# A decoder block with routed experts: KAN chunks cut between the rows' low parts, first KAN rows and two weight units loaded in the last MLP turns, last KAN round written out

## The chip, the cores and the metric

The kernel runs on one core of a Trainium2 chip. The metric is the time of one execution on the device in microseconds (us), here the median of three runs, 2323.81 us. The core has five engines that work side by side and meet through semaphores: TensorE (PE: matmul; PEld: its weight load), VectorE (DVE), ScalarE (ACT), GpSimd (POOL) and SyncE (SP), which here issues nearly all transfers. Sixteen DMA engines carry them out.

## The reference, cut

`x` is (4, 512, 256), 2048 rows of 256. Ahead of the part that matters here stand a self-attention and a cross-attention block.

```python
logits = x @ gate_W                                   # 8 experts
probs = softmax(logits); rw, sel = top_k(probs, 2); rw = rw / rw.sum(-1, keepdims=True)
w_full = sum(one_hot(sel, 8) * rw[..., None], axis=1)
h = gelu(einsum('th,ehf->etf', x, mlp_W1) + mlp_b1)   # experts 0 to 3: MLP, 256 -> 1024 -> 256
mlp_out = einsum('etf,efh->eth', h, mlp_W2) + mlp_b2
basis = lambda h: 1 - tanh((h[..., None] - grid) * 0.5) ** 2          # 8 grid points
h0 = layernorm(x, kan_ln_g0, kan_ln_b0)               # experts 4 to 7: KAN, 256*8 -> 512, 512*8 -> 256
z = einsum('eti,eio->eto', basis(h0), kan_sl_W0) + kan_sl_b0
h1 = layernorm(z, kan_ln_g1, kan_ln_b1)
kan_out = einsum('eti,eio->eto', basis(h1), kan_sl_W1) + kan_sl_b1
out = x + einsum('eth,te->th', concatenate([mlp_out, kan_out]), w_full)
```

## The kernel before

Every matrix product is done with operands split into a high and a low part (`float32r`), three products for one. Each stage is one block of the program: every engine has its own list of instructions, carries it out in order, and waits where a semaphore says so; between blocks all engines meet. The order is written out by hand in the code of each engine; there is no scheduler. A queue is the order of one engine's list: SyncE issues transfers one after another, and one that waits holds those behind it.

**MLP (`mlp_experts`).** The four MLP experts run over all rows, in 16 turns: expert e, batch b of 512 rows, turn 4e + b. A turn is 8 slices f of the hidden width: `up` (L1464), GELU on ScalarE (L1522), a split on VectorE (L1551, L1553), `down` two slices later (L1476). Turns 0 to 3 (expert 0) also route the rows: they transpose the normed rows, ScalarE writes the high part and the full value, and GpSimd writes the low part (`router.low_part`, L1040). TensorE waits for the low part of batch b before its first product of turn b. Expert weights come in raw (`m_raw`) and are split by GpSimd (`split_weights`, L1431, L1433). In turn 4, `Dispatch` finds each row's place in the lists of the KAN experts, and GpSimd sends the rows to DRAM (`listed`).

**KAN weights.** They are split once, as chunks of 128 x 512, and stored to DRAM. Chunks 16 to 31 of each expert are cut during the MLP (`KanSplit`): SyncE fetches a raw chunk (L1309, four rooms), GpSimd cuts it (L1340 high, L1343 low, two rooms), SyncE stores both parts (L1316). A cut waits for its raw chunk and for the stores of the cut two before. GpSimd's list is: `split_weights(0)` with the low part of batch 0 in it, the low parts of batches 1, 2, 3, sixteen cuts, `split_weights(1)`, a send, sixteen cuts, and so on.

**KAN (`kan_experts`).** The listed rows are worked through in 19 rounds of 256 rows, each with the weights of one expert: a first layer of 4 units (24 products of 128x512 each) and a second layer of 8 units (24 products of 128x256 each). TensorE's order is first layer of round r, second layer of round r - 1. In round r, SyncE fetches the weights of a unit as soon as the same unit of the round before is used, and the next rows (`take`) once the present ones are read. ScalarE makes tanh and square, VectorE the high and low part of the basis (L1886, L1889; three rooms). VectorE also writes out the first layer's sum (`evacuate`, L1918), norms it (`layer_norm`, L1927 to L1935), applies gain and shift (L1898 for the first layer, L1908 for the second), and writes the second layer's result times the row's share (`output`, L1956); GpSimd adds it to the rows in DRAM by an indirect transfer (`scatter`, L1762). `pass_on` (L1945 to L1950) hands on the rows' numbers and shares and waits until the scatter before is done. Rounds 2 to 18 are one loop; the second layer of round 18 stands behind it.

## Time and profile before

| | |
|---|---|
| median of 3 runs | 2323.81 us (2317.84 to 2324.31) |
| profiled execution: time, span | 2321.04 us, 2319.2 us |
| TensorE busy, weight load busy | 2069.6 us (89%), 1624.0 us (70%) |
| VectorE, ScalarE, GpSimd busy | 1461.6, 1126.5, 678.5 us |
| mean granted clock of TensorE | 0.956 |
| DMA | 465.76 MB, 201 GB/s over the span |

The attention blocks take the first 920 us of the span, the MLP the time to about 1374 us, KAN the rest. Times are microseconds from the span's start. A row of the timeline names what ended the idle time ahead of it in brackets, with its length. The granted clock is a share of the full 2.4 GHz: 0.50 is the lower level of 1.2 GHz.

### The profile page before, as it was taken

To read this page: it belongs to the slowest core of one execution; us is meant where nothing else is said; L and a number is where in the kernel's file an instruction comes from. 1 tells how busy PE (TensorE), PEld (TensorE's weight loads), DVE (VectorE), ACT (ScalarE), POOL (GpSimd) and SP (SyncE) were. 2 spreads that over 40 slices of the span, in tenths; PEclk is the share of its full clock that TensorE was granted. 3 is DMA by queue.
4 is the path that set the end of the run, shared out by engine and by line. 5 is a ranking of instruction groups with operands and counts; after the bars stand their busy time and mean duration, and the time that the engine had idled before them with its cause. 6 is when DMAs were issued, how large, how long until landed. Compare 5 with 4: busy or idle time off the path is not lost. (4 is left out here: it accounts for less than half of the span.)

```text
span 2319.2 us, 38451 instructions
## 1 busy us (share of the span) xinstructions
PE 2069.6 (89%) x12304; PEld 1624.0 (70%) x12304; DVE 1461.6 (63%) x2948; ACT 1126.5 (49%) x1608; POOL 678.5 (29%) x660
## 2 busy tenths in 40 slices
PE   2898989579999997786999978899999999999995
PEld 1555555345555554675888867798889888988895
DVE  8665666545565654476666644667676767676774
ACT  2675666346565653321222223555465546554652
POOL 3465554533131310407787710000000010001001
PEclk9999999779999998798999989999999999999997
DMA  3343434210000000806547549999899999998962
GB/s 95 108 140 120 163 109 164 82 46 23 7 27 1 0 1 22 247 0 213 169 155 223 162 159 424 384 377 373 345 388 380 375 351 383 384 376 348 386 258 65
DMA packets 161501, 465.76 MB, mean 201 GB/s; under 512 B 23875, under 2 KB 95810, under 8 KB 132112
## 3 DMA queue, kind: packets, MB, share of 16 engines
q1 hardware_dynamic: 154416, 457.69, 52.5%
q0 software_dynamic: 7008, 7.18, 1.7%
q8 instruction: 32, 0.52, 0.1%
q14 instruction: 45, 0.37, 0.1%
HBM read 379.39 MB, written 87.56 MB: 201 GB/s over the span
## 5 line engine op out<-in xcount | busy, mean ns | idle before, releaser
L1815 PE MATMUL psum<-k_w,k_basis_h 128*128 128x256 f32 (+1 forms) x3648 | 814.0, 320 | 35.0 <-DVE k_basis_l L1889 35.0
L1815 PEld LDWEIGHTS psum<-k_w,k_basis_h 128*128 128x128 f32 x3648 | 599.5, 189 | 94.8 <-DVE k_basis_l L1889 17.3
L1815 PE MATMUL psum<-k_w,k_basis_l 128*128 128x256 f32 (+1 forms) x1824 | 580.5, 318 | 0.0
L1815 PEld LDWEIGHTS psum<-k_w,k_basis_l 128*128 128x128 f32 x1824 | 344.9, 189 | 28.2
L1784 ACT ACTIVATE k_square<-k_a,marks 128x1024 f32<-128x1024 f32 x152 | 173.8, 1144 | 384.8 <-DVE k_a L1908 300.8
L1762 POOL DMA_INDIRECT out<-k_Y,k_token x38 | 67.0, 1764 | 905.9 <-DVE k_Y L1956 813.9
L1889 DVE SCALAR_TENSOR_TENSOR k_basis_l<-k_square,k_basis_h 128x1024 fp32r<-128x1024 f32 x228 | 279.4, 1225 | 7.8
L831 DVE CUSTOM_DVE_ANT_0 psum<-psum,x_mask_bias 128x512 f32<-128x512 f32 x256 | 176.1, 703 | 144.7 <-PE psum L608 112.2
L1787 ACT ACTIVATE k_square<-k_square 128x1024 f32<-128x1024 f32 x228 | 242.1, 1062 | 7.3
L1522 ACT ACTIVATE m_hidden<-psum,m_b 128x512 f32<-128x512 f32 x128 | 88.2, 689 | 294.7 <-PE psum L1464 279.9
L834 DVE TENSOR_REDUCE s_neg_max<-psum 128x1 f32<-128x512 f32 x256 | 167.8, 686 | 92.5 <-PE psum L608 92.4
L1886 DVE TENSOR_SCALAR k_basis_h<-k_square 128x1024 fp32r<-128x1024 f32 x228 | 157.5, 691 | 92.5 <-ACT k_square L1787 83.7
L1551 DVE CAST m_hid_h<-m_hidden 128x512 fp32r<-128x512 f32 x128 | 82.0, 641 | 154.1 <-ACT m_hidden L1522 151.9
L1343 POOL TENSOR_TENSOR c_low<-c_raw,c_high 128x512 fp32r<-128x512 f32 x128 | 168.8, 1319 | 24.3 <-POOL c_high L1340 22.2
L739 ACT ACTIVATE x_probsT<-psum 128x512 f32<-128x512 f32 x256 | 143.0, 598 | 63.3 <-PE psum L623 60.7
L739 ACT ACTIVATE s_probsT<-psum 128x512 f32<-128x512 f32 x256 | 140.7, 599 | 50.2 <-PE psum L620 49.0
L1476 PE MATMUL psum<-m_w_h,m_hid_h 128*128 128x256 f32 x512 | 147.5, 288 | 6.3 <-DVE X L1561 4.3
L1476 PE MATMUL psum<-m_w_h,m_hid_l 128*128 128x256 f32 x512 | 145.8, 285 | 0.0
L1476 PE MATMUL psum<-m_w_l,m_hid_h 128*128 128x256 f32 x512 | 145.7, 285 | 0.0
L608 PE MATMUL psum<-x_KT,x_QT 128*128 128x512 f32 x256 | 121.2, 492 | 22.7 <-DVE x_neg_max L831 18.6
L1464 PE MATMUL psum<-hT_h,m_w_h 128*128 (+1 forms) x256 | 106.2, 415 | 27.0 <-POOL m_w_l L1433 15.1
L608 PE MATMUL psum<-s_KT,s_QT 128*128 128x512 f32 x256 | 111.3, 451 | 18.7 <-DVE s_neg_max L834 13.2
(319 smaller groups left out, 3679.2 us busy)
## 6 DMA issues: line engine op xcount, KB each, us to landing
k_w<-w_split SPq DMA_DIRECT2D x76, 2048.0 KB, 9.6
k_w<-w_split SPq DMA_DIRECT2D x152, 1024.0 KB, 8.4
c_raw<-in_kan_sl_W SPq DMA_DIRECT2D x128, 256.0 KB, 4.0
w_split<-c_high SPq DMA_DIRECT2D x128, 256.0 KB, 2.5
w_split<-c_low SPq DMA_DIRECT2D x128, 256.0 KB, 3.1
listed<-d_blank SPq DMA_DIRECT2D x1, 8712.0 KB, 32.9
k_taken<-listed SPq DMA_DIRECT2D x20, 264.0 KB, 2.8
x_mask<-in_mask SPq DMA_DIRECT2D x4, 1024.0 KB, 5.2
```

Of the source, the lines that this page charges most:

```text
L608: pe.matmul(psum[:, S_BANK + s % 2, :], QT[:, h // 2, t * P:(t + 1) * P], KT[:, h, :], start=True, stop=True).then_inc(scores_ready, 1)
L739: act.activation(probsT[:, t % 2, 2 * (u % 2) + i, :], psum[:, C_BANK + c % 3, :], ACT.Exp).then_inc(probs_ready, 1)
L831: ins = dve.tensor_tensor_reduce(out=bank, in0=bank, in1=mask_bias[:, s // 4, :], scale=-1.0, scalar=3e38, op0=ALU.add, op1=ALU.min, accum ...
L834: ins = dve.tensor_reduce(out, bank, AX_X, ALU.max, negate=True)
L1343: pool.tensor_tensor(low, raw, high.bitcast(F32), ALU.subtract).then_inc(self.low_ready, 1)
L1464: ins = pe.matmul(psum[:, f % UP_BANKS, :], lhsT, rhs, start=(i == 0), stop=(i == len(terms) - 1))
L1476: ins = pe.matmul(out, hid[:, f % 4, at], w[:, f, :],  start=(f == 0 and i == 0 and t % 2 == 0), stop=(f == FC - 1 and i == 2), skip_group ...
L1784: ins = act.activation(s, a1[:], ACT.Tanh, bias=const["grid"][:, u:u + 1])
L1787: act.activation(s, s, ACT.Square).then_inc(square_ready, 1)
L1815: ins = pe.matmul(o, x[:, r, q, at], w[:, part, q, :], start=(first and q == 0 and i == 0 and opens), stop=(last and q == 3 and i == 2), s ...
L1886: dve.tensor_scalar(basis_h[:, r], s, -1.0, None, ALU.add).then_inc(basis_high, 1)
L1889: dve.scalar_tensor_tensor(low, wide, 1.0, high.bitcast(F32), ALU.subtract, ALU.subtract).then_inc(basis_ready, 1)
```

## The change

The change has three parts. The four groups of four cuts of expert 0 stand one ahead of each of the low parts of batches 1, 2 and 3 and one behind the last. SyncE, at the end of its list for the MLP and ahead of the stores of X, fetches the rows of KAN round 0 and the first two units of its weights; for that, these tiles take the place that the MLP's raw weights and the chunks' rooms had (`FirstGroup`). In KAN, round 18 is taken out of the loop on TensorE and VectorE: the norm of its first layer is done among the bases of round 17's second layer, its transposes stand ahead of that layer's last unit, and what served a round 19 (a fetch of rows, transposes, an affine step) falls away.

```diff
+class FirstGroup:
+    AHEAD = 2
+    def __init__(self, nc, ctx):
+        with ExitStack() as before:
...
+            self.raw = sb("m_raw", [P, 2, FC, KC * P])
+            self.split_raw = sb("c1_raw", [P, KanSplit.RAW, CHUNK])
+            self.split_parts = sb("c1_high", [P, 2, CHUNK], F32R), sb("c1_low", [P, 2, CHUNK], F32R)
+        self.weights = [ctx.enter_context(nc.sbuf_tensor(f"first_w0_{u}", [P, 2, 4, F2], F32R)) for u in range(self.AHEAD)]
+        self.taken = ctx.enter_context(nc.sbuf_tensor("first_taken", [P, GT, ROW], F32))
...
+    def fetch(self, sp, table, store):
+        row = sp.value_load(table[0:1, 0, 0:1], min_val=0, max_val=SPARE)
+        sp.dma_start(self.taken[:], store.listed[bass.ds(row, GS), :].rearrange("(t p) d -> p t d", p=P)
+                     ).then_inc(self.taken_in, 16)
+        e = sp.value_load(table[0:1, 1, 0:1], min_val=0, max_val=E - 1)
+        for u in range(self.AHEAD):
+            sp.dma_start(self.weights[u][:].rearrange("p x q n -> p (x q n)").bitcast(F32),
+                         store.w0[bass.ds(e, 1), u].rearrange("o p m -> (o p) m")
+                         ).then_inc(self.w0_in[u], 16)
@@ mlp_experts, SyncE @@
                 split.settle(sp)
+                sp.wait_ge(w1_ready, E * FC)
+                sp.wait_ge(w2_ready, E * FC)
+                sp.wait_ge(dispatch.step, dispatch.STEPS)
+                sp.wait_ge(dispatch.sent, 2 * 16 * NT)
+                first.fetch(sp, table, store)
                 for batch in range(B):
@@ mlp_experts, GpSimd @@
                 for b in range(1, B):
+                    for n in range((b - 1) * split.each // B, b * split.each // B):
+                        split.cut(pool, 0, n)
                     router.low_part(pool, b)
-                for n in range(split.each):
+                for n in range((B - 1) * split.each // B, split.each):
                     split.cut(pool, 0, n)
@@ kan_experts, SyncE @@
-                take(0)
                 e = entry(1, 0, 0, E - 1)
-                for u in range(U0):
+                for u in range(first.AHEAD, U0):
                     fetch0(0, u, e)
                 body(1)
                 with sp.Fori(2, TURNS) as turn:
                     body(turn)
-                take(TURNS)
@@ kan_experts, TensorE @@
+                        if u == U1 - 2 and between is not None:
+                            h1_transposes(between)
...
-                with pe.Fori(2, TURNS) as turn:
+                with pe.Fori(2, TURNS - 1) as turn:
                     first_layer(turn)
                     second_layer(turn - 1)
-                h1_transposes(TURNS - 1)
+                first_layer(TURNS - 1)
+                second_layer(TURNS - 2, ahead=False, between=TURNS - 1)
                 second_layer(TURNS - 1, ahead=False)
@@ kan_experts, VectorE @@
                         if u == 1:
                             evacuate(turn, expert(turn))
-                        if u == 4:
+                        if u == 2 and last:
+                            layer_norm(turn)
+                        if u == 4 and not last:
                             h0_affine(turn + 1, expert(turn + 1))
...
-                with dve.Fori(2, TURNS) as turn:
+                with dve.Fori(2, TURNS - 1) as turn:
                     body(turn)
+                body(TURNS - 1, last=True)
+                h1_affine(TURNS - 1, expert(TURNS - 1))
                 output(TURNS - 2)
-                layer_norm(TURNS - 1)
-                pass_on(TURNS - 1, last=True)
-                h1_affine(TURNS - 1, expert(TURNS - 1))
                 for u in range(U1):
                     basis(unit1(TURNS - 1, u), u, room1(TURNS - 1, u))
+                    if u == U1 // 2:
+                        pass_on(TURNS - 1, last=True)
                 output(TURNS - 1)
```

GpSimd, from the end of `split_weights(0)` on, before the change. `hT_l` is the low part of a batch, `c_high` and `c_low` are the parts of a chunk; the last bracket names the semaphores waited for (`c_raw_in` a raw chunk, `c_kept` the stores of a room).

```order
L1433 TENSOR_TENSOR m_w_l<-m_raw,m_w_h 128x256 [waits m_high_ready]
L1040 TENSOR_TENSOR hT_l<-r_hT,hT_h 128x2x512 [waits r_high_ready,r_hT_ready] x3
L1340 TENSOR_SCALAR c_high<-c_raw 128x512 [waits c_raw_in0,c_kept0]
L1343 TENSOR_TENSOR c_low<-c_raw,c_high 128x512 [waits c_high_ready]
L1340 TENSOR_SCALAR c_high<-c_raw 128x512 [waits c_raw_in1,c_kept1]
```

The same place on GpSimd with the change (line numbers of the changed kernel):

```order
L1475 TENSOR_TENSOR m_w_l<-m_raw,m_w_h 128x256 [waits m_high_ready]
L1377 TENSOR_SCALAR c_high<-c_raw 128x512 [waits c_raw_in0,c_kept0]
L1380 TENSOR_TENSOR c_low<-c_raw,c_high 128x512 [waits c_high_ready]
L1377 TENSOR_SCALAR c_high<-c_raw 128x512 [waits c_raw_in1,c_kept1]
L1380 TENSOR_TENSOR c_low<-c_raw,c_high 128x512 [waits c_high_ready]
L1377 TENSOR_SCALAR c_high<-c_raw 128x512 [waits c_raw_in2,c_kept0]
L1380 TENSOR_TENSOR c_low<-c_raw,c_high 128x512 [waits c_high_ready]
L1377 TENSOR_SCALAR c_high<-c_raw 128x512 [waits c_raw_in3,c_kept1]
L1380 TENSOR_TENSOR c_low<-c_raw,c_high 128x512 [waits c_high_ready]
L1071 TENSOR_TENSOR hT_l<-r_hT,hT_h 128x2x512 [waits r_high_ready,r_hT_ready]
```

Four cuts stand ahead of the low part of batch 1, and so ahead of those of batches 2 and 3.

VectorE before the change, at the end of the KAN loop and behind it: the last basis of a second layer, then the result `k_Y` and the norm's first step on `k_Z`.

```order
L1886 TENSOR_SCALAR k_basis_h<-k_square 128x1024 [waits k_unit_used,k_square_ready]
L1889 SCALAR_TENSOR_TENSOR k_basis_l<-k_square,k_basis_h 128x1024 [waits k_basis_high]
L1985 REGISTER_ALU
L1985 COMPARE_AND_BRANCH
L1956 TENSOR_SCALAR k_Y<-psum,k_share 128x256 [waits k_meta_step,k_unit_used]
L1956 TENSOR_SCALAR k_Y<-psum,k_share 128x256
L1927 BN_STATS k_stats<-k_Z 128x6 [waits k_z_out]
```

VectorE with the change, in the round that is written out: the first layer's sum is written to `k_Z`, one basis of the second layer follows, then the norm.

```order
L1966 ISA [waits k_h1T_psum,k_unit_used]
L1966 SCALAR_TENSOR_TENSOR k_Z<-psum,k_bias 128x512 x2
L1934 TENSOR_SCALAR k_basis_h<-k_square 128x1024 [waits k_unit_used,k_square_ready]
L1937 SCALAR_TENSOR_TENSOR k_basis_l<-k_square,k_basis_h 128x1024 [waits k_basis_high]
L1975 BN_STATS k_stats<-k_Z 128x6 [waits k_z_out]
```

The norm of the last group moved from behind the loop to between two bases of the second layer before it.

TensorE before the change: the last products of the loop, then the transposes of `k_Z` and the last second layer.

```order
L1815 MATMUL psum<-k_w,k_basis_l 128x256
L1866 REGISTER_ALU
L1866 COMPARE_AND_BRANCH
L1837 MATMUL psum<-ident,k_Z 128x128 [waits k_a1_ready,k_z_normed]
L1837 MATMUL psum<-ident,k_Z 128x128 x7
L1815 MATMUL psum<-k_w,k_basis_h 128x256 [waits k_basis_ready,k_w1_in0,k_y_ready]
```

TensorE with the change: the same transposes.

```order
L1860 MATMUL psum<-k_w,k_basis_l 128x256
L1882 MATMUL psum<-ident,k_Z 128x128 [waits k_a1_ready,k_z_normed]
L1882 MATMUL psum<-ident,k_Z 128x128 x7
L1860 MATMUL psum<-k_w,k_basis_h 128x256 [waits k_basis_ready,k_w1_in7]
L1860 MATMUL psum<-k_w,k_basis_h 128x256
```

They moved ahead of the last unit (`k_w1_in7`) of the second-last second layer.

## Rows read from the trace of the kernel before

**Rows 1.** Busy time by stretch: engines, PE clock, DMA share, GB/s.

```profile
core 0: us, PE busy (x) PEld busy (x) DVE busy (x) ACT busy (x) POOL busy (x), PEclk, DMA share, GB/s
...
1092.00:1096.00 4.00, 4.00 (x14) 3.42 (x14) 0.61 (x2) 0.69 (x1) 3.68 (x7) 0.50 0.26 92
...
1373.80:1500.00 126.20, 99.72 (x511) 83.91 (x511) 63.32 (x117) 50.24 (x58) 3.20 (x2) 0.88 0.95 388
...
2265.80:2319.20 53.40, 26.00 (x201) 25.40 (x200) 24.22 (x47) 17.27 (x16) 6.23 (x4) 0.77 0.16 43
```

**Rows 2.** Timeline, TensorE in the MLP: start, us, instruction, [idle before <-releaser].

```profile
973.17 0.49 PE L1464 MATMUL psum<-hT_h,m_w_h 128*128 x1 [1.91 <-POOL hT_l L1040]
...
1008.93 0.50 PE L1464 MATMUL psum<-hT_h,m_w_h 128*128 x1 [0.48 <-POOL hT_l L1040]
...
1037.29 1.09 PE L990 MATMUL psum<-ident,r_Hn 128*128 128x128 f32 x8 [2.46 <-DVE r_Hn L1069]
1043.04 0.50 PE L1464 MATMUL psum<-hT_h,m_w_h 128*128 128x512 f32 x1 [0.29 <-POOL hT_l L1040]
...
1091.67 0.79 PE L1464 MATMUL psum<-hT_h,m_w_h 128*128 128x512 f32 x1 [15.13 <-POOL m_w_l L1433]
```

**Rows 3.** Timeline, GpSimd in the MLP's first turns.

```profile
970.58 2.35 POOL L1040 TENSOR_TENSOR hT_l<-r_hT,hT_h 128x1024 fp32r<-128x1024 f32 x1 [16.36 <-ACT r_hT L1020]
...
1040.60 2.38 POOL L1040 TENSOR_TENSOR hT_l<-r_hT,hT_h 128x1024 fp32r<-128x1024 f32 x1 [31.91 <-ACT r_hT L1020]
1042.95 0.79 POOL L1340 TENSOR_SCALAR c_high<-c_raw 128x512 fp32r<-128x512 f32 x1
...
1053.11 1.27 POOL L1343 TENSOR_TENSOR c_low<-c_raw,c_high 128x512 fp32r<-128x512 f32 x1 [0.18 <-POOL c_high L1340]
...
1090.41 0.41 POOL L1431 TENSOR_SCALAR m_w_h<-m_raw 128x256 fp32r<-128x256 f32 x1
```

**Rows 4.** Timeline, SyncE: the first raw chunks.

```profile
964.27 1.38 SPq L1309 DMA_DIRECT2D c_raw<-in_kan_sl_W  x3
...
971.31 1.44 SPq L1309 DMA_DIRECT2D c_raw<-in_kan_sl_W  x1
```

**Rows 5.** The tile c_raw from 960 to 975 us: these four transfers.

```profile
DMA to landing us min/median/max: 5.7/5.9/6.3
```

**Rows 6.** The page's part 6, DMA issues: count, KB each, median us to landing.

```profile
w_split<-c_low SPq DMA_DIRECT2D x128, 256.0 KB, 3.1
```

**Rows 7.** Timeline from the MLP's end to KAN's first transposes.

```profile
1375.63 0.37 SPq L1414 DMA_DIRECT2D out<-X  x1
1377.97 0.41 SPq L1713 DMA_DIRECT2D k_taken<-listed  x1
...
1380.81 1.12 PE L1826 MATMUL psum<-ident,k_taken 128*128 128x128 f32 x4 [6.99 <-DMA k_taken<-listed]
```

**Rows 8.** Timeline, KAN's third and fourth round: VectorE's wait for the scatter, TensorE.

```profile
1490.11 0.17 DVE L1945 CAST k_token<-k_meta 128x2 uint32<-128x2 f32 x1 [12.68 <-DMA out<-k_Y,k_token]
...
1492.68 1.22 PE L1815 MATMUL psum<-k_w,k_basis_h 128*128 128x512 f32 x2 [6.73 <-DVE k_basis_l L1889]
...
1537.20 0.17 DVE L1945 CAST k_token<-k_meta 128x2 uint32<-128x2 f32 x1 [5.38 <-DMA out<-k_Y,k_token]
```

**Rows 9.** Timeline, VectorE in the last two second layers.

```profile
2244.28 0.68 DVE L1886 TENSOR_SCALAR k_basis_h<-k_square 128x1024 fp32r<-128x1024 f32 x1
2245.00 1.22 DVE L1889 SCALAR_TENSOR_TENSOR k_basis_l<-k_square,k_basis_h 128x1024 fp32r<-128x1024 f32 x1
...
2277.21 1.90 DVE L1908 TENSOR_SCALAR k_a<-psum,k_affine 128x256 f32<-128x256 f32 x4 [0.91 <-DVE k_share L1946]
...
2288.59 0.69 DVE L1886 TENSOR_SCALAR k_basis_h<-k_square 128x1024 fp32r<-128x1024 f32 x1 [0.96 <-PE psum L1815]
...
2307.55 0.87 DVE L1956 TENSOR_SCALAR k_Y<-psum,k_share 128x256 f32<-128x256 f32 x2 [6.13 <-PE psum L1815]
```

**Rows 10.** Timeline, TensorE around the last second layer.

```profile
2272.48 1.97 PE L1837 MATMUL psum<-ident,k_Z 128*128 128x128 f32 x8 [6.65 <-DVE k_Z L1935]
...
2283.51 0.76 PE L1815 MATMUL psum<-k_w,k_basis_h 128*128 128x256 f32 x2 [9.06 <-DVE k_basis_l L1889]
```

More of the change, by code:

```diff
@@ L924, in experts, with sb @@
             dispatch = Dispatch(nc, inner, psum, const, dram, rows, router, table, store)
-            split = KanSplit(nc, inner, "c1", const, dram, store, 16, CHUNKS - 16, const["split"], E * 16)
-            mlp_experts(nc, X, psum, const, dram, share, hT_h, hT_l, router, dispatch, split, early, store, summed_in)
-        kan_experts(nc, psum, const, early, table, store, summed_in)
+            split = KanSplit(nc, inner, "c1", const, dram, store, 16, CHUNKS - 16, const["split"], E * 16, first)
+            mlp_experts(nc, X, psum, const, dram, share, hT_h, hT_l, router, dispatch, split, early, first, table, store, summed_in)
+        kan_experts(nc, psum, const, early, first, table, store, summed_in)
 R_BANK = 6
+class FirstGroup:
+    AHEAD = 2
+    def __init__(self, nc, ctx):
+        with ExitStack() as before:
+            def sb(name, shape, dt=F32):
+                return before.enter_context(nc.sbuf_tensor(name, shape, dt))
+            self.raw = sb("m_raw", [P, 2, FC, KC * P])
[3 more added lines that the diff above has]
+        self.taken = ctx.enter_context(nc.sbuf_tensor("first_taken", [P, GT, ROW], F32))
+        self.w0_in = [ctx.enter_context(nc.semaphore(f"first_w0_in{u}")) for u in range(self.AHEAD)]
+        self.taken_in = ctx.enter_context(nc.semaphore("first_taken_in"))
+    def fetch(self, sp, table, store):
[7 more added lines that the diff above has]
+                         ).then_inc(self.w0_in[u], 16)
 class Router:
@@ L1277, with __init__ @@
     RAW = 4
-    def __init__(self, nc, ctx, name, const, dram, store, first, each, signals, done=0):
+    def __init__(self, nc, ctx, name, const, dram, store, first, each, signals, done=0, rooms=None):
         def sb(what, depth, dt=F32):
@@ L1284, in __init__ @@
         self.const, self.dram, self.store, self.first, self.each = const, dram, store, first, each
-        self.raw, self.high, self.low = sb("raw", self.RAW), sb("high", 2, F32R), sb("low", 2, F32R)
+        if rooms is None:
+            self.raw, self.high, self.low = sb("raw", self.RAW), sb("high", 2, F32R), sb("low", 2, F32R)
+        else:
+            self.raw, (self.high, self.low) = rooms.split_raw, rooms.split_parts
         self.raw_in, self.kept, self.high_ready, self.low_ready = signals
@@ L1343, in cut, with mlp_experts @@
         pool.tensor_tensor(low, raw, high.bitcast(F32), ALU.subtract).then_inc(self.low_ready, 1)
-def mlp_experts(nc, X, psum, const, dram, share, hT_h, hT_l, router, dispatch, split, early, store, summed_in):
+def mlp_experts(nc, X, psum, const, dram, share, hT_h, hT_l, router, dispatch, split, early, first, table, store, summed_in):
     TURNS = E * B
@@ L1368, in mlp_experts @@
         w2_h, w2_l = sb("w2_h", [P, FC, D], F32R), sb("w2_l", [P, FC, D], F32R)
-        raw = sb("raw", [P, 2, FC, CH])
+        raw = first.raw
         b1 = sb("b1", [P, E, FC])
@@ L1637, with kan_experts @@
 ROOMS = 3
-def kan_experts(nc, psum, const, early, table, store, summed_in):
+def kan_experts(nc, psum, const, early, first, table, store, summed_in):
     TURNS = GROUPS
@@ L1679, in sem @@
             return ctx.enter_context(nc.semaphore(f"k_{name}"))
-        w0, w1 = sb("w0", [P, U0, 2, 4, F2], F32R), sb("w1", [P, U1, 2, 4, D], F32R)
-        taken = sb("taken", [P, GT, ROW])
+        w0_rest, w1 = sb("w0", [P, U0 - first.AHEAD, 2, 4, F2], F32R), sb("w1", [P, U1, 2, 4, D], F32R)
+        w0 = [first.weights[u][:] if u < first.AHEAD else w0_rest[:, u - first.AHEAD] for u in range(U0)]
+        taken = first.taken
         a0, a1 = sb("a0", [P, KC, GS]), sb("a1", [P, C2, GS])
@@ L1957, in output, with body @@
                                           ALU.mult).then_inc(y_ready, 1)
-                def body(turn, second=False):
+                def body(turn, second=False, last=False):
                     for u in range(U0):
```

17 lines of the change are left out of this document (11 added, 6 removed).

## The prediction

> **What bounds the kernel now.** I read the table by stretch first, then TensorE's idle times, then for each long idle the engine that ended it. TensorE is busy for 99.72 of the 126.2 us in which the KAN part starts and for 26.00 of the last 53.4 us [rows 1]. Outside these stretches it hardly waits, and nothing that the change touches can be won there. In the MLP it stands 15.13 us at 1091.67, where expert 1 starts (the fifth turn, turn 4), for GpSimd's split weights [rows 2]. GpSimd got to them late: it idles 31.91 us and 16.36 us ahead of low parts, and cuts its sixteen KAN chunks only after the last of these, from 1042.95 on; the first weights follow at 1090.41 [rows 3]. At the KAN start TensorE waits 6.99 us for the rows [rows 7], in KAN's third round 6.73 us for bases that stand behind a VectorE wait for a scatter [rows 8], and ahead of the last second layer 6.65 and 9.06 us [rows 10].
>
> **Part 1, the cuts.** Two things happen, with opposite signs.
> (a) The stall at 1091.67 goes. Four cuts stay behind the last low part instead of sixteen; at the pace of [rows 3] (1042.95 to the end of the fourth cut at 1054.38, 11.4 us) they are done long before TensorE gets there, and GpSimd then splits as fast as TensorE frees the weights. That gives 15.1 us. After it TensorE also ran at a granted clock of 0.50, the lower level of 1.2 GHz, for at least 4 us [rows 1], about 2 us of work lost, which come back; VectorE's ranking work in that turn then meets a faster TensorE, for which I give back 0.6 us (an estimate). Together -16.5 us, bounds -13 and -17.5. What is late next: nothing within 8 us, GpSimd's later sends and cuts start earlier than now.
> (b) Four cuts now stand ahead of the low part of batch 1, and turn 1 waits for exactly that low part: TensorE already idles 1.91 us for it at 973.17 [rows 2]. GpSimd is idle for 16.36 us before 970.58, but it has nothing to cut then: SyncE issues the first raw chunks at 964.27 [rows 4] and they land 5.7 us later at the earliest [rows 5], at 970.0. So the whole group lies on the path. At the pace of before, 11.4 us, the low part starts at 981.4 instead of 970.58: +10.9 us. The third and fourth cut must wait until the stores of the first two have landed (two rooms); SyncE issues these only after 972.75, behind the fourth raw chunk, issued at 971.31 [rows 4] and landing 6.3 us later [rows 5], at 977.6, while expert 1's weights are still coming in. With a store's 3.1 us [rows 6] the third cut starts near 979 rather than 976.5. I take +12.5. Ends: four cuts without any store wait, 4 x (0.79 + 0.18 + 1.27) = 9.0 [rows 3], give +8.5; a store trip of 4 us from 977.6 for each of the two rooms in turn gives +15.
> By the Trainium skill (DMA: Bandwidth & Descriptors, section "Queues, rings and completion order") descriptors of one issuer's ring are taken in ring order, so the stores would have to wait for the weights and the fourth chunk ahead of them. The pace of before alone would give +10.9, ring order about +13; the landing of the fourth chunk, slower than the median, leans to the latter.
> The groups ahead of the low parts of batches 2 and 3 fit into idle times of 31.91 us and more [rows 3], so they cost nothing on GpSimd. They do run under VectorE. Turn 3 with most of the cuts under it took 1091.67 - 15.13 - 1043.04 = 33.5 us; turn 2 took 34.1 [rows 2], of which 2.46 + 1.09 belong to transposes that turn 3 lacks, so cuts cost some 3 us per dozen. Eight go into turns 1 and 2, eight or more leave turn 3: I take 0, bounds -2 and +3.
> MLP in all: -16.5 + 12.5 = -4.0 us.
>
> **Part 2, the early fetch.** The three transfers are issued by SyncE behind the last chunk stores and ahead of the X stores, when the waits put ahead of them have long been met; they queue nothing that is needed soon, since the last X store follows VectorE's last addition (issued at 1375.63 [rows 7]). TensorE can then transpose as soon as the KAN block opens. That is before SyncE's first KAN issue at 1377.97, which follows a table read, and after 1376.0, where the last X store is issued: against 1380.81 the gain lies between 2.8 and 4.8 us; a block needs some time to open, and I take -3.4. Everything up to the end of round 0 shifts with it; the two units fetched early were not what TensorE waited for.
> The stall at 1492.68 is VectorE's wait of 12.68 us for the scatter at 1490.11, against 5.38 us one round later [rows 8]: the scatter runs beside a backlog of weights (DMA share 0.95 over this stretch [rows 1]). Two units less are to be loaded (4.2 MB, 11 us at the stretch's 388 GB/s [rows 1]). But the next unit goes into a room that TensorE must have used first, so I estimate that DMA idles 5 to 6 of these 11 us, and TensorE itself is 3.4 us earlier: against TensorE the backlog ends only 2 to 3 us sooner. I take -2, bounds 0 and -8 (the stall and its slow restart gone).
>
> **Part 3, the last round.** Now the time from TensorE's end of the second-last second layer (2272.48 - 6.65 = 2265.83 [rows 10]) to the last product (2307.5 [rows 9]) is 41.7 us: idle, transposes, idle, a first unit of 5.0 us (2283.51 to 2288.55 [rows 9, 10]) and seven of 2.71. In the new order the norm of the last group stands between bases 2 and 3 of the second-last layer. In the present times: basis 2 ends at 2245.00 + 1.22 = 2246.2 [rows 9], the norm takes 5.8 (6.65 less the 0.87 of a Y write [rows 9, 10]), the next basis 1.95: 2254.0. TensorE, which began the layer some 1.3 us before the basis that starts at 2244.28, has three units and dries out at 2251.1: a new idle of 2.9. Five units and the transposes follow, 13.6 + 1.0, to 2268.6; the transposes end one unit before. From VectorE's affine step to the first product is 2283.51 - 2277.21 = 6.3 us [rows 9, 10], so the last layer starts at 2265.9 + 0.2 + 6.3 = 2272.4 after 3.8 us of idle, and ends 8 x 2.71 later, at 2294.1: -13.4. The output of the second-last round is done in these 3.8 us; its scatter has until the fifth basis, some 11 us. If an idle of 2.9 or 3.8 lets the clock fall, a unit takes 5.0 once: 2.3 us each. I count one: -11.3, bounds -8.8 and -13.4. The code written out has to be fetched as well; nothing in the rows prices that, I put 0 to 1 us into the bounds.
>
> **Sum** against the profiled run's own 2321.04: -4.0 - 3.4 - 2 - 11.3 = -20.7, 2300.3 us. That run lies 2.8 us below the median, inside the runs' 2317.84 to 2324.31; half of this added, I say 2302.
>
> **Rivals.**
> *The cuts cost turn 1 nothing.* For: the 16.36 us of idle in front of the low part. Against: the chunks land when it ends. Then -33: 2289. Chance 0.11.
> *The scatter stall goes wholly*, as two units less empty the queue in time. For: 11 us of transfers saved against a wait only 7.3 us over the next round's. Against: the room that must be free first. 2296. Chance 0.12.
> *GpSimd slows VectorE in turns 1 and 2.* For: the 3 us per dozen above; turn 2 already waits 2.46 us for VectorE [rows 2]. The eight cuts then cost 3 us with nothing back in turn 3, and the early fetch gives its lower end: 2306. Chance 0.12. The Trainium skill (SBUF — State Buffer, section "Who interferes with whom") has a lock on a port pair that the two engines share, and the loser blocks for the whole instruction; turn 3's length bears out that there is a cost, not that it is the full one.
> *The change doesn't do what it says*: the group of cuts moves the stall of expert 1 to turn 1 in full (+15 or more), and the prefetch finds TensorE waiting for something else. Then -11 from the last round is all: 2310. Chance 0.06.
> *Slower.* One mechanism: a group of four cuts that takes longer than GpSimd's idle ahead of a low part. From about 33 us it eats the whole gain on turn 1 alone, and there the later groups come out from under their 31.91 us too; at 40 us: 40 + 2 x 8 in the low parts, less 16.5 + 16.7, is +23, 2344. For: store trips as long as the 12.68 us wait for a scatter [rows 8] would make such a group. Against: 11.4 us in [rows 3], and the weights that fill the queue are through after a few us. Chance 0.03.
>
> **How the numbers follow.** The forecast itself has 0.56 and a range of its own of 2296 to 2308 from the bounds, added as independent. The range that leaves out 2 in 10 is 2290 to 2311. A change of 0.3% (7 us) is about what a measurement of this kernel can tell from none: faster by more 0.92, within it 0.05, slower by more 0.03.
>
> **What would show it.** In the new profile: TensorE idle 13 to 16 us ahead of turn 1 with GpSimd's low part as releaser, and under 2 us where expert 1 starts; the first KAN transposes with no wait for rows and their first products 6.9 us later; one idle of 3 us in the second-last layer and one of 4 before the last, in place of 6.65 and 9.06. If the first idle is missing the time is near 2289; if it reappears at turns 2 and 3 I am wrong on the side of slower.

## The result, and the profile after

The changed kernel takes 2316.16 us (median of 20 runs, 2311.77 to 2320.91) against 2322.35 us for the kernel before (20 runs, 2315.26 to 2329.47). The ratio is 0.9979, interval 0.9972 to 0.9986: some 5 us faster, within the 0.3% that count as no change here. The forecast was 2302 us with 2290 to 2311 around it, so the time lies 14 us above the forecast and outside the range. The profiled execution of the changed kernel took 2317.67 us, with a span of 2315.8.

Almost every row that the prediction asked for is there. TensorE's long idles in the timeline of the changed kernel (start, us, instruction, idle before and what ended it):

```profile
941.17 0.80 PE L1508 MATMUL psum<-hT_h,m_w_h 128*128 128x512 f32 x1 [10.76 <-POOL hT_l L1071]
...
988.46 0.79 PE L1508 MATMUL psum<-hT_h,m_w_h 128*128 x1 [14.44 <-POOL hT_l L1071]
...
1078.43 0.60 PE L1035 MATMUL psum<-ident,r_shares 128*8 128x128 f32 x4 [2.10 <-DVE r_shares L1152]
...
1375.10 1.08 PE L1871 MATMUL psum<-ident,first_taken 128*128 128x128 f32 x4 [2.62 <-PEq L1418]
1382.43 1.19 PE L1860 MATMUL psum<-first_w,k_basis_h 128*128 128x512 f32 x2 [6.24 <-DVE k_basis_l L1937]
...
1485.81 1.22 PE L1860 MATMUL psum<-k_w,k_basis_h 128*128 128x512 f32 x2 [4.39 <-DVE k_basis_l L1937]
...
2258.65 0.59 PE L1860 MATMUL psum<-k_w,k_basis_h 128*128 128x256 f32 x2 [2.30 <-DVE k_basis_l L1937]
...
2279.26 0.71 PE L1860 MATMUL psum<-k_w,k_basis_h 128*128 128x256 f32 x2 [3.63 <-DVE k_basis_l L1937]
```

Turn 1 waits 14.44 us for the low part where it waited 1.91 [rows 2], and expert 1 starts without the 15.13 us. The first KAN transposes no longer wait for the rows but for the block to open (6.99 us before [rows 7], 2.62 now), round 2 waits 4.39 us instead of 6.73 [rows 8], and the end has idles of 2.30 and 3.63 in place of 6.65 and 9.06 [rows 10]. What the prediction had left out is the long stretch between. In each KAN round TensorE makes one short pause, ahead of the sixth second-layer unit; fifteen rounds lie between these two rows. Timeline of the kernel before:

```profile
1514.42 0.50 PE L1815 MATMUL psum<-k_w,k_basis_h 128*128 128x256 f32 x2 [0.38 <-DVE k_basis_l L1889]
...
2210.90 0.50 PE L1815 MATMUL psum<-k_w,k_basis_h 128*128 128x256 f32 x2 [0.38 <-DVE k_basis_l L1889]
```

and of the changed kernel:

```profile
1508.96 0.50 PE L1860 MATMUL psum<-k_w,k_basis_h 128*128 128x256 f32 x2 [0.25 <-DVE k_basis_l L1937]
...
2215.81 0.51 PE L1860 MATMUL psum<-k_w,k_basis_h 128*128 128x256 f32 x2 [0.25 <-DVE k_basis_l L1937]
```

Before: 696.48 us, 46.43 a round. After: 706.85 us, 47.12 a round. The changed kernel enters the stretch 5.5 us ahead and leaves it 4.9 us behind. It does not wait more in it (the pause is even shorter): the products themselves are slower. Groups by line with shapes kept apart, from 1560 to 2172 us, of the kernel before (count, busy us, mean ns of one, idle before):

```profile
L1815 PE MATMUL psum<-k_w,k_basis_h 128*128 128x256 f32 x1707 | 299.3, 280 | 5.3 <-DVE k_basis_l L1889 5.3
L1815 PE MATMUL psum<-k_w,k_basis_h 128*128 128x512 f32 x832 | 262.4, 396 | 0.0
```

and of the changed kernel:

```profile
L1860 PE MATMUL psum<-k_w,k_basis_h 128*128 128x256 f32 x1662 | 304.0, 285 | 3.5 <-DVE k_basis_l L1937 3.5
L1860 PE MATMUL psum<-first_w,k_basis_h 128*128 128x512 f32 x416 | 130.6, 394 | 0.0
L1860 PE MATMUL psum<-k_w,k_basis_h 128*128 128x512 f32 x416 | 129.5, 392 | 0.0
```

By these means a product of 256 columns has become 5 ns longer and one of 512 columns 2 to 4 ns shorter. The busy times of products overlap, though, so what a round loses is worked out from their starts. From one start to the next, over the same stretch of the two traces, it is 116.1 ns before and 121.2 ns after for 256 columns; for 512 columns it is 233.3 ns before, and after it 227.5 ns for k_w and 233.5 ns for first_w, the two units fetched early. A round has 192 products of 256 columns, and 48 of 512 columns on each of the two tiles: 192 x 5.1 - 48 x 5.8 = +0.70 us, which is the whole 0.69. In the timeline of the kernel before, the groups of three products follow each other every 0.34 us (in some rounds every 0.35 to 0.36),

```profile
1566.17 0.39 PE L1815 MATMUL psum<-k_w,k_basis_h 128*128 128x256 f32 x2
1566.40 0.28 PE L1815 MATMUL psum<-k_w,k_basis_l 128*128 128x256 f32 x1
1566.51 0.39 PE L1815 MATMUL psum<-k_w,k_basis_h 128*128 128x256 f32 x2
```

in the changed kernel every 0.36; here in its last units, with VectorE's next instruction below:

```profile
2299.18 0.40 PE L1860 MATMUL psum<-k_w,k_basis_h 128*128 128x256 f32 x2
2299.42 0.28 PE L1860 MATMUL psum<-k_w,k_basis_l 128*128 128x256 f32 x1
2299.54 0.40 PE L1860 MATMUL psum<-k_w,k_basis_h 128*128 128x256 f32 x2
...
2304.05 0.88 DVE L2004 TENSOR_SCALAR k_Y<-psum,k_share 128x256 f32<-128x256 f32 x2 [6.61 <-PE psum L1860]
```

The granted clock is 1.00 in this stretch in both kernels. VectorE is idle in these last rows (from 2304.05 - 6.61 = 2297.44 on), and so is everything else beside TensorE. Busy time from there to the last product (TensorE, weight load, VectorE, ScalarE, GpSimd, then clock, DMA share and GB/s):

```profile
2297.44:2303.70 6.26, 6.26 (x54) 6.26 (x54) 0.00 (x1) 0.00 (x0) 0.00 (x0) 1.00 0.00 0
```

The slow pace stays with no other engine at work and no transfer under way, so it is not work beside the products that slows them.

### The profile page after: what moved, and what is told of

The parts are those of the page before. It is cut to its first block and busy times, and to the rows that moved or that the text cites. A ratio compares the mean times of both kernels' runs of the same rounds, so it can differ in the third digit from the quotient of the medians.

```text
span 2315.8 us, 38350 instructions
## 1 busy us (share of the span) xinstructions
PE 2078.8 (90%) x12263; PEld 1638.3 (71%) x12300; DVE 1456.0 (63%) x2946; ACT 1125.8 (49%) x1608; POOL 681.1 (29%) x660
## 5 line engine op out<-in xcount | busy, mean ns | idle before, releaser
L1860 PE MATMUL psum<-k_w,k_basis_h 128*128 128x256 f32 (+1 forms) x3040 | 638.0, 308 | 14.9 <-DVE k_basis_l L1937 14.9
L1860 PEld LDWEIGHTS psum<-k_w,k_basis_h 128*128 128x128 f32 x3040 | 494.9, 192 | 47.1 <-DVE k_basis_l L1937 16.4
L1860 PE MATMUL psum<-k_w,k_basis_l 128*128 128x256 f32 (+1 forms) x1520 | 464.6, 306 | 0.0
L1860 PEld LDWEIGHTS psum<-k_w,k_basis_l 128*128 128x128 f32 x1520 | 292.1, 192 | 12.3
L1860 PE MATMUL psum<-first_w,k_basis_h 128*128 128x512 f32 x608 | 194.8, 402 | 12.7 <-DVE k_basis_l L1937 12.7
L1860 PEld LDWEIGHTS psum<-first_w,k_basis_h 128*128 128x128 f32 x608 | 115.0, 192 | 40.4 <-issue 13.3
## 6 DMA issues: line engine op xcount, KB each, us to landing
k_w<-w_split SPq DMA_DIRECT2D x38, 2048.0 KB, 10.4
```

What stands on the lines that cost most here:

```text
L1860: ins = pe.matmul(o, x[:, r, q, at], w[:, part, q, :], start=(first and q == 0 and i == 0 and opens), stop=(last and q == 3 and i == 2), s ...
```

## The experiments

The theory, called 'address' below: the pace depends on where the tiles lie. The changed kernel allocates the rows' tile (256 rows as 128 x 2 x 264 values of 4 bytes, 2112 bytes in each partition) ahead of k_w0 and k_w1, where it stood behind them; 2112 is 16 x 128 + 64, so both move by 64 against the bases, which stay. Rivals: 'code' (a loop of one turn less and a written-out round) and 'traffic' (weights that land at other times). Below, "distance" is the start address of a weight tile within its partition, in bytes, less that of k_basis_h, as a remainder by 256. In the kernel before it is 192 for all KAN weights (k_w1 begins at 108960, k_basis_h at 190944); in the changed kernel 0 for k_w1 and for the third and fourth first-layer units, 192 for the two of first_w.

**Weights back by 64.**

```diff
+        sb("pad0", [P, 16])
         w0_rest, w1 = sb("w0", [P, U0 - first.AHEAD, 2, 4, F2], F32R), sb("w1", [P, U1, 2, 4, D], F32R)
+        sb("pad1", [P, 16])
```

> The changed kernel with 64 bytes left free ahead of the KAN weights k_w0 and k_w1, and 64 behind them: both now begin at addresses with the remainder 32 by 128 within a partition, as in the kernel before (in the changed kernel 96, because first_taken's 2112 bytes lie ahead of them); nothing else moves. Theory 'address': TensorE's products read these weights at a pace that depends on where they begin; a unit of the second layer takes 2.72 to 2.83 us as before instead of 2.88, a KAN round about 46.4 instead of 47.1, fifteen rounds some 10 us less: about 2306 us, ratio to before 0.993 to 0.994. Rival 'code' (the written-out last round moves the loop and its fetching): 2.88 and 47.1 stay, 2316. Rival 'traffic' (weights arrive at other times beside the products): likewise 2316.

Measured: 2302.25 us, ratio 0.9913 (0.9894 to 0.9931). A round takes 46.16 us (from 1509.71 to 2202.12, 15 rounds):

```profile
L1862 PE MATMUL psum<-k_w,k_basis_h 128*128 128x256 f32 x1688 | 293.0, 278 | 5.2 <-DVE k_basis_l L1939 5.1
L1862 PE MATMUL psum<-first_w,k_basis_h 128*128 128x512 f32 x440 | 136.5, 391 | 0.0
```

128 bytes that nobody reads give 14 us. That is the forecast's 2302, and more than 'address' asked for: the products of first_w, whose distance is now 64 (the second 64 bytes move the bases too), are 3 ns shorter than in the changed kernel. So the kernel before is not only restored: a round is 0.27 us shorter than its 46.43, over 4 us in sixteen or seventeen rounds, for which the forecast had no term. That the time meets the 2302 is in part luck.

**The reverse, in the kernel before.**

```diff
-        w0, w1 = sb("w0", [P, U0, 2, 4, F2], F32R), sb("w1", [P, U1, 2, 4, D], F32R)
-        taken = sb("taken", [P, GT, ROW])
+        w0 = sb("w0", [P, U0, 2, 4, F2], F32R)
+        taken = sb("taken", [P, GT, ROW])
+        w1 = sb("w1", [P, U1, 2, 4, D], F32R)
```

> The kernel before with one allocation moved: the rows' tile k_taken (2112 bytes) between k_w0 and k_w1 instead of behind both, so that k_w1 begins with the remainder 96 by 128, at the very address that it has in the changed kernel; code, transfers and their order are unchanged. Theory 'address': second-layer units at 2.88 us instead of 2.72 to 2.83, a round 47.3 to 47.5 instead of 46.44 (the first layer keeps 0.70 per three products), 17 to 19 rounds: 13 to 18 us slower than before, 2336 to 2341. Rivals 'code' and 'traffic': no change from before, 2322.

Measured: 2333.8 us, ratio 1.0058 (1.0038 to 1.0079), a round 47.29 us (1512.68 to 2222.00).

```profile
L1816 PE MATMUL psum<-k_w,k_basis_h 128*128 128x256 f32 x1652 | 301.2, 284 | 3.3 <-DVE k_basis_l L1890 3.3
```

No instruction, no transfer and no order differs from the kernel before, and it is 0.6% slower. Code and traffic are out as causes. The time fell 2 us short of the range given, and the interval reaches into it.

**A place for each unit.** k_w1 as eight tiles, each 32 bytes further by 256 than the one before.

```diff
+        def placed(name, pad, shape):
+            if pad:
+                sb(f"pad_{name}", [P, pad])
+            return sb(name, shape, F32R)
+        w0_rest = [placed(f"w0_{u}", pad, [P, 2, 4, F2]) for u, pad in enumerate((8, 16))]
+        w1 = [placed(f"w1_{u}", pad, [P, 2, 4, D]) for u, pad in enumerate((48, 8, 8, 8, 8, 8, 8, 8))]
```

> The changed kernel with the KAN weights as single tiles, each at its own place: the eight second-layer units begin at remainders 0, 32, 64, 96, 128, 160, 192, 224 by 256, the third and fourth first-layer units at 0 and 64 by 128; the bases keep theirs. Theory 'address': the pace differs from unit to unit with the remainder, the units at 32 and 160 take 2.72 to 2.83 us, those at 96 and 224 2.88; 0 and 64 are open (2.6 to 2.9). Rivals 'code' and 'traffic': all eight alike, 2.88. If the pace is carried on from unit to unit (a phase, not an address), neighbours are alike whatever their remainder.

Measured: 2310.22 us in a single run, a round 46.97 us.

```profile
L1866 PE MATMUL psum<-k_w,k_basis_h 128*128 128x256 f32 x1672 | 300.5, 282 | 3.7 <-DVE k_basis_l L1943 3.6
```

From the starts in the round at 1584.51, the units at remainders 0, 32 and 64 (distances 32, 64, 96) take 2.80, 2.83 and 2.87 us, the last two (remainders 192 and 224, distances 224 and 0) 2.84 and 2.87. The unit at remainder 160, distance 192, comes to 2.73 when the 0.12 of its late first group is taken off. So the pace goes with the unit's place, and it takes more than the remainder by 128 to tell it: 32 and 160, alike in that, differ. Distance 192 is the fast one again, and 0 the slow one with 96.

**Distance or remainder.** The changed kernel with other pads: 64 bytes behind the weights only (shown); 32 ahead of them only; 32 ahead and 64 behind.

```diff
         w0_rest, w1 = sb("w0", [P, U0 - first.AHEAD, 2, 4, F2], F32R), sb("w1", [P, U1, 2, 4, D], F32R)
+        sb("pad1", [P, 16])
```

> The changed kernel with 64 bytes left free behind k_w1 only: the weights stay where the changed kernel has them (remainder 96 by 128), the bases move from remainder 96 to 32. Theory 'distance' (TensorE reads weights and bases at once, and what counts is how the two stand to each other, 64 apart by 128 is good, 0 is bad): second-layer units at 2.72 to 2.83 us, 2303 to 2308 us. Theory 'remainder' (the weights' own place counts): 2.88 us, 2316.

> The changed kernel with 32 bytes left free ahead of k_w0 and k_w1: weights and bases all begin at a multiple of 128 (distance 0, remainder 0). 'Distance': 2.88 us and 2316. 'Remainder': as the units at 0 of the run with single tiles, 2.80 to 2.84 us, 2308 to 2311; if whole multiples are the best place, under 2.72 us and under 2302.

> The changed kernel with 32 bytes ahead of the KAN weights and 64 behind them: weights at remainder 0, bases at 64 by 128 (distance 64, both at multiples of 64). 'Distance': 2.72 us, 2302. 'Remainder': the same as with 32 bytes ahead alone.

Measured, each in a single run: 2305.61, 2313.67 and 2304.67 us, rounds of 46.50, 47.11 and 46.59 us. The groups of the three, in this order:

```profile
L1861 PE MATMUL psum<-k_w,k_basis_h 128*128 128x256 f32 x1669 | 293.5, 280 | 4.8 <-DVE k_basis_l L1938 4.8
```

```profile
L1861 PE MATMUL psum<-k_w,k_basis_h 128*128 128x256 f32 x1663 | 304.3, 285 | 3.2 <-DVE k_basis_l L1938 3.2
```

```profile
L1862 PE MATMUL psum<-k_w,k_basis_h 128*128 128x256 f32 x1674 | 293.9, 280 | 4.6 <-DVE k_basis_l L1939 4.5
```

Distance wins. With weights and bases both at whole multiples of 128 the pace is the slow one (distance 0), and the weights at the changed kernel's own place are fast as soon as the bases move by 64. In the first and the third run first_w (distances 128 and 96) is no faster than the products of 512 columns before, 233 ns from start to start; these two price the distance of k_w alone, at some 11 us against the changed kernel.

**The bases alone.** In the runs so far that moved the bases, ScalarE's and VectorE's tiles moved along with them. Here 64 bytes lie ahead of both basis tiles (shown), or between the high and the low ones.

```diff
+        sb("pad0", [P, 16])
         basis_h, basis_l = sb("basis_h", [P, ROOMS, 4, GS], F32R), sb("basis_l", [P, ROOMS, 4, GS], F32R)
+        sb("pad1", [P, 48])
```

> The changed kernel with 64 bytes left free between k_square and k_basis_h, and 192 behind k_basis_l: only the two basis tiles move by 64; weights, k_a0, k_a1, k_square, and by 256 everything behind, stand as in the changed kernel. Theory 'TensorE's own two reads' (bases as stationary operand, weights as moving operand): second-layer units 2.72 to 2.83 us, rounds 46.2 to 46.6, 2304 to 2308. Rival 'VectorE's or ScalarE's tiles' (what they read and write beside the products): 2.88 and 47.1, 2316.

> The same 64 bytes between k_basis_h and k_basis_l, so that only the low bases move; in each group of three products the third has them as stationary operand. 'TensorE's own two reads': one of three weight loads stands well, so three products take between 0.345 and 0.355 us, a unit 2.76 to 2.84, rounds 46.4 to 46.9. Rival 'VectorE's or ScalarE's tiles': as in the run before. If only one pair decides (high bases against the weights, or low), it is 2.72 to 2.83 or 2.88 in full.

Measured, each in a single run: 2304.84 and 2313.55 us, rounds of 46.49 and 46.77 us.

```profile
L1862 PE MATMUL psum<-k_w,k_basis_h 128*128 128x256 f32 x1673 | 293.5, 280 | 5.0 <-DVE k_basis_l L1939 5.0
```

```profile
L1863 PE MATMUL psum<-k_w,k_basis_h 128*128 128x256 f32 x1689 | 303.6, 283 | 3.7 <-DVE k_basis_l L1940 3.7
```

Moving the two basis tiles and nothing else restores the fast pace; moving the low bases alone gives a pace between (units of 2.82 to 2.83 us). The distance that counts is the one between what TensorE loads as stationary operand (the bases) and what it streams (the weights). The pace between speaks for each load counting by itself.

**The three parts alone.** The kernel before with one part each; the second with the two 64-byte pads, so that k_w keeps its distance of 192 (first_w gets 64).

> The kernel before with the first part of the change alone (cuts in fours ahead of the low parts); no tile moves. Prediction's term: -4.0 us (expert 1's stall and its cold restart -16.5, turn 1 +12.5), 2318, ratio 0.998. Rival, by the changed kernel's rows: the waits come to about the same as before, 0 to -2.5 us.

> The kernel before with the second part of the change alone (early rows and two units), with 64 bytes ahead of and behind the KAN weights so that weights and bases stand to each other as before. Prediction's terms: -3.4 and -2, together -5.4 us, 2317, ratio 0.9977. If the distance between tiles is all that was missed, the same -5.4; the first-layer units of first_w, 0.69 instead of 0.70 in the run with the 64 bytes, give 2 to 3 us more: -8, 2314.

> The kernel before with the third part of the change alone (last round written out); no tile moves. Prediction's term: -11.3 us, bounds -8.8 and -13.4, 2311, ratio 0.995. Rival 'code' (the loop, now of one turn less, is fetched otherwise): rounds of 47 instead of 46.44, then the gain is lost and the ratio is 0.999 to 1.001.

| part | predicted | measured | ratio, interval |
|---|---|---|---|
| 1, cuts | -4.0 | -1.6 us | 0.9993 (0.9976 to 1.0010) |
| 2, early fetch | -5.4 | -10.9 us | 0.9953 (0.9938 to 0.9969) |
| 3, last round | -11.3 | -11.2 us | 0.9952 (0.9937 to 0.9967) |
| all, with the 128 bytes of pad | -20.7 | -20.2 us | 0.9913 (0.9894 to 0.9931) |

(Ratio less one, times 2323.6 us, the median before beside the first three, or 2322.34 beside the last.) Part 2 gives more than its terms because of a distance again: its rounds take 46.12 us where the kernel before needs 46.43, with first_w at 391 ns:

```profile
L1861 PE MATMUL psum<-first_w,k_basis_h 128*128 128x512 f32 x431 | 133.8, 391 | 0.0
```

Sixteen or seventeen rounds of 0.31 are 5 us, and the rest is near the 5.4. The same goes for the last row of the table: with the over 4 us of first_w taken off, it is some -16 us and not -20.2. The three single runs with k_w at 192 and first_w no faster than before (2305.61, 2304.67, and 2304.84 with the bases alone moved) lie 12.7, 13.7 and 15.8 us under the kernel before of their own series. In the last round with part 3 alone the two idles stand as forecast (2.9 and 3.8):

```profile
2256.63 0.77 PE L1814 MATMUL psum<-k_w,k_basis_h 128*128 128x256 f32 x2 [2.62 <-DVE k_basis_l L1891]
...
2276.91 0.77 PE L1814 MATMUL psum<-k_w,k_basis_h 128*128 128x256 f32 x2 [3.78 <-DVE k_basis_l L1891]
```

**No cut ahead of turn 1.** The changed kernel with its first sixteen cuts dealt 0, 6, 6 and 4.

```diff
-                    for n in range((b - 1) * split.each // B, b * split.each // B):
+                    for n in range((0, 0, 0, 6)[b], (0, 0, 6, 12)[b]):
```

> The changed kernel with its sixteen first cuts dealt otherwise: none ahead of the low part of batch 1, six each ahead of those of batches 2 and 3, four behind the last. Theory 'the group ahead of batch 1 is the whole loss of part 1': the wait of 14.4 us ahead of turn 1 falls to 2 or 3, nothing reappears at turns 2 and 3 (six cuts take 17 us there, idle time ahead of those low parts is over 21), expert 1 still starts without a stall: 12 us less than the changed kernel, 2304. Rival 'the waiting only moves' (GpSimd or VectorE late at turn 2 or at expert 1): under 5 us won, 2311 to 2316.

Measured: 2308.21 us, ratio 0.9948 (0.9933 to 0.9964), 8 us less than the changed kernel, not 12; in the two traces the MLP is 5.4 us of it. Timeline of its TensorE at turns 1, 2 and 3:

```profile
973.59 0.49 PE L1508 MATMUL psum<-hT_h,m_w_h 128*128 x1 [1.91 <-POOL hT_l L1071]
...
1012.71 0.50 PE L1508 MATMUL psum<-hT_h,m_w_h 128*128 x1 [1.99 <-POOL hT_l L1071]
...
1050.85 0.50 PE L1508 MATMUL psum<-hT_h,m_w_h 128*128 128x512 f32 x1 [1.79 <-POOL hT_l L1071]
```

The wait ahead of turn 1 is back at 1.91, and the turn starts 14.9 us earlier (2.6 of that it already had at turn 0). But turn 1 is longer. Busy time by stretch (TensorE, weight load, VectorE, ScalarE, GpSimd, then clock and DMA), turn 1 here

```profile
973.59:1012.71 39.12, 32.07 (x181) 27.21 (x181) 27.40 (x76) 11.58 (x21) 14.06 (x14) 0.91 0.49 147
```

and in the changed kernel:

```profile
988.46:1024.65 36.19, 31.96 (x180) 27.53 (x181) 21.75 (x74) 11.67 (x21) 9.81 (x10) 0.90 0.33 100
```

VectorE is busy 5.65 us more in it for two instructions more, and the turn takes 2.9 us more; turn 2 takes 38.1 against 34.6 (1024.65 to 1059.29). It is the splits of the hidden tile that grow: in this turn those during which GpSimd is idle take 0.42 us (high part) and 0.69 us (low part), those beside a GpSimd instruction up to 2.17 and 1.70 us. Six cuts in such a turn, under VectorE's own work, cost about 3 us, which hands 6.4 of the 12.3 us back. Both expectations are half right: the 12 us were there, and half of them only moved. In the changed kernel four cuts cost 0.4 (36.19 against 1008.93 - 973.17 = 35.76 [rows 2]).

**Both repairs, and a third.** The 128 bytes with the cuts dealt 0, 6, 6, 4; then (shown) the same cuts with distance 0 for all four first-layer units, where 512-column products had followed each other fastest, and 192 for k_w1.

```diff
+        sb("pad0", [P, 48])
+        w0_rest = sb("w0", [P, U0 - first.AHEAD, 2, 4, F2], F32R)
+        sb("pad1", [P, 48])
+        w1 = sb("w1", [P, U1, 2, 4, D], F32R)
+        sb("pad2", [P, 16])
```

> The 64 bytes ahead of and behind the KAN weights together with the cuts dealt 0, 6, 6 and 4. If the two losses are independent: 2302.3 (the 64 bytes alone) less the 7.9 us that the cuts alone gave against the changed kernel: 2294, ratio to before 0.988. If they share something (transfers of the MLP's end that the later start of KAN hid), half of that: 2298.

> The cuts dealt 0, 6, 6, 4, and the KAN tiles placed so that all first-layer weights begin at the same remainder by 256 as the bases (distance 0) and the second-layer weights 192 further by 256. Theory 'distance', read from the runs so far: at 0 three 512-column products take 0.68 us instead of 0.70, at 192 three 256-column products 0.34: a first-layer unit 5.44 to 5.46 us instead of 5.60, four units in each of 19 rounds 10 to 12 us less than the run with 64 bytes and these cuts: ratio to before 0.982 to 0.984, some 2280 us. If first-layer weights gain only where k_w0 lies and not where first_w lies (the tile, not the distance): 5 to 6 us less, 0.985. If distance matters only for 256 columns: no gain, 0.987.

Measured: 2290.05 us, ratio 0.9873 (0.9856 to 0.9889), and 2292.58 us, ratio 0.9864 (0.9839 to 0.9890). The first beats both kernels and adds up. The second misses its 0.982 to 0.984: it is not measurably better than the first (the intervals overlap) although its first_w products take 389 ns instead of 391 and its k_w ones 394 instead of 398. TensorE's waits from 1520 to 2210 us (total, times, longest), of the first and of the second:

```profile
PE psum L1862 <- DVE k_basis_l L1939: 5.9, 16, 0.4
```

```profile
PE psum L1864 <- DVE k_basis_l L1941: 9.6, 26, 0.9
```

A round is 46.28 us in the one and 46.25 in the other: 3.7 us of what the quicker first layer saves in fifteen rounds turns into waits for VectorE's bases. The rest of the missing gain is not settled.

## Why the prediction missed

**The failed step** is the sentence on the stretches between: "Outside these stretches it hardly waits, and nothing that the change touches can be won there." The change moved tiles that are read in every round, and 10 us were lost there. Part 2 was priced by its transfers alone; that it also puts the rows' tile ahead of the weights, and with it moves them against the bases, got no term, so the steady rounds went into the sum at nothing. They cost 15 x 0.69 = 10.4 us between the two rows shown, and the second-layer units ahead of and behind these rows are slow as well. With k_w's distance restored and first_w no faster than before, three single runs take 2304.67 to 2305.61 us: some 11 of the 14 us, and inside the forecast's range. The rest of the 14 is of the size of what the terms below were off by. Neither the rivals nor the bounds held such a case; the nearest, "the change doesn't do what it says" at 2310, has another mechanism.

**Part 1, stall and price right, small terms missing.** That the group ahead of turn 1 lies on the path was right, and so was its price: 14.44 - 1.91 = 12.5 us, the value taken. Turns 2 and 3 did not wait longer, as said. But MLP in all, from the transposes of turn 0 (927.27 before, 928.47 after) to TensorE's end (1380.81 - 6.99 = 1373.82 [rows 7], 1375.10 - 2.62 = 1372.48), went from 446.55 to 444.01 us: -2.5 instead of -4.0. Alone it measured -1.6, with both nothing and -4.0 inside the interval. The stall's own term held: from the start of turn 3 to expert 1's first product it was 1091.67 - 1043.04 = 48.6 us and is 1093.24 - 1059.29 = 33.9, and the 2 us of "work lost" at the lower clock came back. Windows of the changed kernel, the 4 us from expert 1's first product and those from turn 1's (the last three numbers are clock, DMA share and GB/s):

```profile
1093.24:1097.24 4.00, 4.00 (x25) 3.50 (x24) 2.80 (x4) 0.69 (x1) 3.50 (x7) 1.00 0.00 0
988.46:992.46 4.00, 4.00 (x12) 3.42 (x13) 0.15 (x1) 0.94 (x2) 3.39 (x4) 0.50 0.72 215
```

Expert 1 starts at the full clock, with 25 products in 4 us where the kernel before had 14 at 0.50 [rows 1]. It is turn 1 that now starts at 1.2 GHz, behind its 14.44 us; turns 1 and 2 are 0.4 and 0.5 us longer, where the cuts under VectorE were put at nothing.

The low part of batch 0 came 1.5 us later than before (10.76 against 9.22 us of idle), and the sum had no such term. It follows the split of expert 0's weights, which GpSimd starts 10.5 us after SyncE issues the first raw ones (923.59 to 934.08), against 8.9 before (922.40 to 931.33). That is not chance: it is 9.7 to 10.9 us in the twelve traces with part 2's tiles and 8.8 to 9.4 in the four without, so it belongs to part 2. What in part 2 delays these transfers no run tells.

**The stores in part 1.** Before the third of the four cuts GpSimd stands 5.33 us. Its timeline in the changed kernel:

```profile
971.91 0.62 POOL L1377 TENSOR_SCALAR c_high<-c_raw 128x512 fp32r<-128x512 f32 x1 [14.91 <-DMA c_raw<-in_kan_sl_W]
...
981.74 0.62 POOL L1377 TENSOR_SCALAR c_high<-c_raw 128x512 fp32r<-128x512 f32 x1 [5.33 <-issue]
...
985.79 2.34 POOL L1071 TENSOR_TENSOR hT_l<-r_hT,hT_h 128x1024 fp32r<-128x1024 f32 x1
```

SyncE's in the same stretch, the fourth raw chunk and the first stores:

```profile
973.06 1.63 SPq L1346 DMA_DIRECT2D c_raw<-in_kan_sl_W  x1
974.74 0.43 SPq L1353 DMA_DIRECT2D w_split<-c_high  x1
975.21 0.47 SPq L1353 DMA_DIRECT2D w_split<-c_low  x1
```

GpSimd's row names no releaser; by the code the third cut waits for the stores of the first. They were issued behind the fourth chunk, as said, and from their issue to the cut it is 981.74 - 975.21 = 6.5 us, twice the 3.1 of [rows 6]. Turn 0 began 2.7 us later in this trace (941.17 against 938.43). With that taken off, the first cut starts at 969.2, where 970.0 was estimated, the third at 979.0, "near 979", and the low part at 983.1, 12.5 us after 970.58. So the wait for the stores came out as it was forecast. That fits the order within a ring of the Trainium skill (DMA: Bandwidth & Descriptors, section "Queues, rings and completion order"), but the wait alone cannot tell ring order from busy transfers, and it was not tried apart.

**Part 2, right but for the distance and the raw weights above.** From TensorE's MLP end to the first products: 1382.43 - 1372.48 = 9.95 us against 1387.73 - 1373.82 = 13.91 in the trace of before, -4.0 for -3.4. From there to the restart in round 2: 103.4 us against 105.0, -1.6 for -2, with slower products already in it.

**Part 3, right in its path, one slow unit short.** Alone it measured -11.2 us for -11.3, with an interval from -14.6 to -7.7. The traces give less: from the first product of round 18's first layer to the start of the last product it is 2307.24 - 2219.48 = 87.8 us before and 2300.92 - 2222.11 = 78.8 with part 3 alone, -9.0. Both idles let the clock fall (in the changed kernel to a mean of 0.57 over the 4 us behind each), and one slow unit was counted; with two, the prediction's own bound is -8.8. (One makes -13.4 + 2.3 = -11.1; the sum says -11.3.) So the close -11.2 owes something to luck. In two of eight traces (the 128 bytes with the cuts dealt 0, 6, 6, 4, and the pads of 32 and 64 bytes) the clock stays at 1.00 behind the first idle. The idle ahead of the second-last layer's remaining units is 0.3 to 0.6 us shorter than forecast.

**Rivals.** None came true. Turns 1 and 2 of the changed kernel grew by 0.4 and 0.5 us, not by 3 together; with six cuts a turn they did grow by some 3 us each.

## What to carry to other kernels

A change that adds or moves a tile moves every tile allocated behind it; where TensorE is the bound, compare the time from one product's start to the next, before and after, in a stretch where nothing was meant to change, ahead of any reading of waits. If it differs at the same granted clock, compare the start addresses of the stationary and the moving tiles, and try a pad of 64 bytes: one line of it gave some 11 us here (a single run), two lines 14. Work that is moved out of a wait onto an engine beside VectorE is not free even where its own engine was idle: count the busy time of both over the stretch.

## What the runs showed of the hardware that was not expected

TensorE's pace at full granted clock depends on how its two operands lie to each other. With 256 columns three products start every 0.34 us, in some rounds every 0.35 to 0.36, at distance 192 by 256, and every 0.36 at distance 0 (280 and 285 ns in the profile's means): 2.72 or 2.83 us against 2.88 for a unit of 24. With 512 columns it is the other way: from start to start a product takes 233.3 to 233.5 ns at 192, 227.0 to 227.7 at 0 and 229.1 at 64, and at 96, 128 and 160 it takes 233.3 to 234.0.

| run | distance k_w1 | 256 columns, ns | round, us |
|---|---|---|---|
| before | 192 | 280 | 46.43 |
| weights back by 64 (first_w at 64) | 192 | 278 | 46.16 |
| bases alone moved | 192 | 280 | 46.49 |
| weights at multiples of 128, bases 64 further | 192 | 280 | 46.59 |
| low bases alone moved | 0 high, 192 low | 283 | 46.77 |
| changed kernel | 0 | 285 | 47.12 |
| all at multiples of 128 | 0 | 285 | 47.11 |
| rows' tile between, kernel before | 0 | 284 | 47.29 |

The Trainium skill (SBUF — State Buffer, section "Who interferes with whom") gives TensorE two read ports, one for the moving operand and one for the weight load, calls them independent, and has TensorE never wait on anyone. On ports shared with other engines nothing here speaks against it; on the two reads of TensorE itself the runs differ, by up to 6% of the products' time, and the measurement decides. Why a distance of 0 hurts 256 columns and helps 512, and why the same distance of 192 shows two paces, 2.72 and 2.83, from round to round, no run here tells.
